# A new front for an eight-core mixer and MLP kernel, with five instead of seven hidden tiles computed separately in the first block

## The chip, the cores and the metric

The kernel runs on all eight cores of one Trainium2 chip. Every core works on 256 rows (two tiles of 128; for the mixer these are positions of its own four heads of the batch); nothing is exchanged between cores. The metric is the device time of the slowest core in microseconds (us), as the median of three runs. The engines are called by their short names: PE is TensorE (matrix multiplication), DVE is VectorE, ACT is ScalarE, POOL is GpSimd, SP is SyncE, which only issues transfers.

## The reference, cut to what matters

```python
x = x + tanh(g_xattn) * mixer(ctx, ctx, layernorm(x), ssm_kernel, D, head_dim=8)
x = x + tanh(g_ffn)  * ffn(layernorm(x), W1, B1, W2, B2, LN_G, LN_B)

# mixer: kv[i,j] = k_i * v_j; out_j = sum_i (causal_conv(kv[i,j], ssm_kernel) + D * kv[i,j]) * q_i
# ffn, six blocks: x = gelu(x @ W1[i].T + B1[i]) @ W2[i].T + B2[i] + x; x = layernorm(x) * G[i] + Bt[i] (not after the last)
```

x is (8, 256, 512) in float32, the hidden size of each block is 2048, that is 16 tiles of 128.

## The kernel before

**The front** is the mixer. A core has two tiles of rows, A and B. PE turns the context (`turn_context`, L472) and the normalised x (`turn_q`, L480); ACT spreads both out of PSUM; DVE (tile A) and POOL (tile B) form products of the context with itself (`near_pairs` L351, `far_pairs` L342). The convolution is a matrix product with a table of taps (`conv`, L508). Its results come in eight units (four for A, then four for B). For each unit DVE multiplies the convolution in PSUM with q into a buffer of eight terms (`products`, L883 to L890, three buffers in rotation), and the eight terms are added up (`add_up`): on POOL as a tree of three additions (L786 to L789), on DVE as one reduction (L898). `SUMMED_BY` says which engine takes which unit: POOL 0, 1, 4, 6, DVE 2, 3, 5, 7. `fold` (DVE, L906, and for B the copy L909; for A ACT copies, L731) adds the rows that overlap between neighbouring spans and writes `mixT`. PE turns that back (`turn_out`, L520), DVE adds it to x (`add_mix`, L916), and `norm` (L930 to L940) with a power computed on POOL (`variance_power`, L777, L778) gives the normalised rows `xn`, which PE turns again (`turn`, L532).

**The six blocks** are the MLP. A hidden tile t is computed in one of two ways. The first `plain(L)` tiles (7 in block 0, 3 later) are computed separately for A and B in full float32 from the raw weights (`up` with L554: four products of 128 columns for each of A and B, each of them two passes in the trace). The other tiles are computed for both at once, with weights and activations split into a high and a low part (L566, L567, L568: twelve products of 256 columns). The way back (`down`, L581 to L583) is three split products of 512 columns for each hidden tile and each of A and B. The high part of a weight is made by ACT (`split_hi`, L674), the low part by DVE or POOL (`split_lo`, L370). The low part of an activation is made by `hidden_lo` (L385), on POOL for the separate tiles of A in block 0.

**The order** is written out by hand. `steps(L)` gives PE its order: in block 0 the tiles of A come first; after the fifth of them (`MIX_OUT_AT = 4`) stand `down(0, A)` and then `turn_out(B)`; `turn` of B comes after more of A's `down` steps, and then the tiles of B. Each engine runs its own list in order, with semaphores between the lists. POOL's list is, before block 0: `pool_pairs(B, 0)`, sums 0 and 1, `pool_pairs(B, 1)`, the split of the first pair of W2 tiles (`EARLY_SPLITS[0]`), the power for norm A, sums 4 and 6, `hidden_lo` of A's tiles 0 and 1, the split `EARLY_SPLITS[1]`. SP issues the loads; `load_w1(0, 2)`, which tile 8 needs, waits until B's tile 3 has been computed, since it goes into the same buffer.

## Time and profile before

| | before |
|---|---|
| median of three runs | 341.61 us (341.43 to 341.72) |
| the profiled execution's own time | 341.98 us |
| its span on the slowest core (core 4) | 339.0 us |
| spans of the eight cores | 336.1 to 339.0 us |
| PE busy in the span | 317.0 us (94%) |
| DVE, ACT, POOL busy | 237.4, 193.0, 104.8 us |
| mean granted clock of PE, core 4 | 0.973 |

The span runs from the first to the last instruction of one core. The execution's own time is 2.98 us longer than the slowest span, and 0.37 us above the median of the runs. Busy shares are averages over the front, where all engines are needed, and the blocks, where PE is hardly ever idle. Matmuls are pipelined, so the duration shown for one is longer than the distance to the next. The granted clock is 1.0 at PE's level of 2.4 GHz and 0.5 at 1.2 GHz. In the timeline a line gives the start and the duration, and for a merged line the whole stretch; a bracket tells the idle time of the engine ahead of it and what ended it.

### The profile page before, as it was taken

The page shows a single profiled execution, that of the slowest core. Times are in us where ns is not written, and L with a number is a line of the kernel's source. Part 1 is how long each engine was busy: PE and PEld are TensorE (multiplying, and loading weights), DVE is VectorE, ACT ScalarE, POOL GpSimd, SP SyncE. Part 2 cuts the span into 40 slices and gives each one's busy share as a digit, 9 for nine tenths or more (in the row PEclk, how much of TensorE's full clock was granted, in tenths as well). Part 3 has the DMA queues.
Part 4 walks back from the last instruction along what each step waited for, and adds up shares of the span by engine and source line. Part 5 has one row for each costly group of instructions (what it writes and reads, how often), then busy time and mean ns, then how long its engine had stood idle before and what let it go on. Part 6 is the DMA issues. An engine that isn't in the chain of part 4 may idle for free.

```text
span 339.0 us, 5455 instructions; the slowest of 8 cores (336.1 to 339.0 us)
## 1 busy us (share of the span) xinstructions
PE 317.0 (94%) x1984; PEld 278.6 (82%) x1984; DVE 237.4 (70%) x389; ACT 193.0 (57%) x380; POOL 104.8 (31%) x119
## 2 busy tenths in 40 slices
PE   5596867999999999999999999999999999998995
PEld 5374667989888899889999889998898998897984
DVE  3669997786467969369974579773599754799411
ACT  3056041687527959059884179781499750797420
POOL 3478473400019300048000084000390000794000
PEclk9599895999999999999999999999999999999999
DMA  7991003477951599703799205998137894065001
GB/s 146 308 261 70 1 0 124 132 228 263 262 204 29 208 276 309 260 7 126 249 296 338 80 10 207 257 326 241 49 126 245 270 313 135 0 219 155 2 0 62
DMA packets 11289, 57.56 MB, mean 170 GB/s; under 512 B 1792, under 2 KB 1792, under 8 KB 5120
## 3 DMA queue, kind: packets, MB, share of 16 engines
q1 hardware_dynamic: 11232, 57.22, 53.3%
q8 instruction: 16, 0.26, 0.3%
q0 software_dynamic: 32, 0.00, 0.3%
q14 instruction: 9, 0.07, 0.1%
HBM read 56.70 MB, written 0.52 MB: 169 GB/s over the span
## 4 chain that ended last, share of the span: by engine, by line
PE 81%; DVE 9%; DMA 4%; issue 2%; POOL 1%; ACT 1%; POOLq 0%; DVEq 0%
PE ps L581 13%; PE ps L583 12%; PE ps L582 12%; PE ps L554 10%; PE ps L566 10%; PE ps L567 9%; PE ps L568 9%; PE ps L508 3%; DMA skip_sb<-skip 3%; DVE summed L898 2%; DMA w_raw<-w 2%; PE ps L532 1%; DVE w_lo L370 1%; DVE prod L883 1%; DVE prod L886 1%
## 5 line engine op out<-in xcount | busy, mean ns | idle before, releaser
L566 PE MATMUL ps<-xT_hi,w_hi 128*128 128x256 f32 x296 | 82.6, 279 | 1.5 <-DVE w_lo L370 1.1
L567 PE MATMUL ps<-xT_lo,w_hi 128*128 128x256 f32 x296 | 82.0, 277 | 0.0
L568 PE MATMUL ps<-xT_hi,w_lo 128*128 128x256 f32 x296 | 82.0, 277 | 0.0
L689 ACT ACTIVATE h_hi<-ps,b 128x256 fp32r<-128x256 f32 (+1 forms) x118 | 51.8, 439 | 51.0 <-PE ps L568 28.4
L566 PEld LDWEIGHTS ps<-xT_hi,w_hi 128*128 128x128 f32 x296 | 55.6, 188 | 6.9 <-issue 3.9
L777 POOL TENSOR_SCALAR var_eps<-mv 128x1 f32<-128x1 f32 x12 | 3.5, 291 | 185.1 <-DVE mv L931 185.1
L370 DVE TENSOR_TENSOR w_lo<-w_raw,w_hi 128x1024 fp32r<-128x1024 f32 x40 | 55.2, 1381 | 6.7 <-ACT w_hi L674 6.0
L567 PEld LDWEIGHTS ps<-xT_lo,w_hi 128*128 128x128 f32 x296 | 55.7, 188 | 2.6
L568 PEld LDWEIGHTS ps<-xT_hi,w_lo 128*128 128x128 f32 x296 | 55.6, 188 | 0.0
L385 DVE TENSOR_TENSOR h_lo<-ps,h_hi 128x256 fp32r<-128x256 f32 (+1 forms) x101 | 37.9, 379 | 22.9 <-ACT ps L690 22.8
L554 PEld LDWEIGHTS ps<-xT_full,w_raw 128*128 128x128 f32 x352 | 43.3, 197 | 3.6 <-issue 1.7
L554 PE MATMUL ps<-xT_full,w_raw 128*128 128x128 f32 x352 | 44.4, 283 | 0.4 <-DVE prod L890 0.4
L674 ACT ACTIVATE w_hi<-w_raw 128x1024 fp32r<-128x1024 f32 x40 | 42.8, 1071 | 2.4 <-DMA w_raw<-w 2.4
L690 ACT ACTIVATE ps<-ps,b 128x256 f32<-128x256 f32 (+1 forms) x101 | 42.8, 423 | 0.0
L581 PE MATMUL ps<-w_hi_a,h_hi 128*128 128x512 f32 x96 | 40.5, 422 | 0.9 <-DVE h_lo L385 0.9
L581 PE MATMUL ps<-w_hi_b,h_hi 128*128 128x512 f32 x96 | 38.2, 398 | 0.0
L582 PE MATMUL ps<-w_lo_a,h_hi 128*128 128x512 f32 x96 | 38.2, 398 | 0.0
L583 PE MATMUL ps<-w_hi_a,h_lo 128*128 128x512 f32 x96 | 38.0, 396 | 0.0
L583 PE MATMUL ps<-w_hi_b,h_lo 128*128 128x512 f32 x96 | 37.8, 393 | 0.0
L582 PE MATMUL ps<-w_lo_b,h_hi 128*128 128x512 f32 x96 | 37.5, 391 | 0.0
L370 DVE TENSOR_TENSOR w_lo_b<-w_raw,w_hi_b 128x1024 fp32r<-128x1024 f32 x24 | 30.4, 1266 | 9.0 <-ACT w_hi_b L674 8.4
L370 DVE TENSOR_TENSOR w_lo_a<-w_raw,w_hi_a 128x1024 fp32r<-128x1024 f32 x22 | 31.4, 1429 | 4.1 <-ACT w_hi_a L674 3.7
(91 smaller groups left out, 463.7 us busy)
## 6 DMA issues: line engine op xcount, KB each, us to landing
w_raw<-w SPq DMA_DIRECT2D x48, 1024.0 KB, 7.7
vec_b<-bias SPq DMA_DIRECT2D x6, 256.0 KB, 11.6
vec_gamma<-gamma SPq DMA_DIRECT2D x5, 256.0 KB, 9.0
vec_beta<-beta SPq DMA_DIRECT2D x5, 256.0 KB, 9.6
lags<-taps SPq DMA_DIRECT2D x4, 256.0 KB, 8.4
ca<-ctx_in SPq DMA_DIRECT2D x2, 256.0 KB, 6.1
y<-x SPq DMA_DIRECT2D x2, 256.0 KB, 8.3
mixed_out<-base SPq DMA_DIRECT2D x2, 256.0 KB, 2.1
```

The source lines that it names most:

```text
L370: eng.tensor_tensor(flat(lo), flat(raw), flat(hi).bitcast(F32), ALU.subtract).then_inc(w_lo_ready[split_engine(item)], 1)
L385: eng.tensor_tensor(h_lo[:, t, c], full, h_hi[:, t, c].bitcast(F32), ALU.subtract).then_inc(h_ready[lo_engine(L, t, who)], 1)
L554: last = pe.matmul(ps[:, bank, 0:P], w1_raw[:, (t // 4) % 2, t % 4, c * P:(c + 1) * P], xT_full[:, c, cols(who)], start=(c == 0), stop=(c ...
L566: pe.matmul(acc_h, hi, xT_hi[:, c, :], start=(c == 0), stop=False)
L567: pe.matmul(acc_h, hi, xT_lo[:, c, :], start=False, stop=False)
L568: last = pe.matmul(acc_h, lo, xT_hi[:, c, :], start=False, stop=(c == LC - 1))
L581: pe.matmul(acc, h_hi[:, t, rows], hi, start=(t == 0), stop=False)
L582: pe.matmul(acc, h_hi[:, t, rows], lo, start=False, stop=False)
L583: pe.matmul(acc, h_lo[:, t, rows], hi, start=False, stop=(t == NH - 1)).then_inc(down_done, 1)
L674: act.activation(flat(hi), flat(raw), ACT.Copy).then_inc(w_hi_ready, 1)
L689: act.activation(h_hi[:, t, c], source, ACT.Gelu, bias=bias)
L690: act.activation(into, source, ACT.Gelu, bias=bias).then_inc(gelu_done, 1)
```

## The change

All of it lies in the front and in block 0, apart from three small instructions of `norm`.

1. The eight sums go to POOL and DVE in alternation (POOL 0, 2, 4, 6, DVE 1, 3, 5, 7). DVE's sum is now the same tree of additions as POOL's. Both engines' last addition is cut in two, writes `mixT` directly, the overlapping rows into a second half of it, and `fold`, its copies and ACT's copies are gone.
2. `turn_out` is eight full matrix products against the identity (two for each of four column groups, accumulated) instead of four transposes; the second adds the overlap.
3. POOL's order: `pool_pairs(B, 0)`, sum 0, `pool_pairs(B, 1)`, sum 2, the power, sums 4 and 6, the split `EARLY_SPLITS[0]`, `hidden_lo` of tiles 0 and 1. `EARLY_SPLITS[1]` is made on DVE.
4. DVE's order: `norm(0, A)`, sum 5, products 6, products 7, sum 7, `EARLY_SPLITS[1]`, `add_mix(B)`; the additions of the skip term to the taps are spread between the products; the end of the first normalisation is on DVE.
5. `conv` uses more PSUM banks (`Y_BANKS`); the last q transposes stand inside the second convolution; `turn(0, A)` stands after all convolutions.
6. x comes ahead of the first taps on SP's queue; the small skip load is issued by ACT and not by POOL. Zero fills cover the gaps only.
7. PE does 9 idle products ahead of the first transposes and 14 behind them (before 5 and 3).
8. `plain(0)` is 5 and not 7; a split of W1's tiles 4 and 5 is added behind B's tile 0, and two splits stand behind joint tiles 5 and 6.

```diff
-        return 7 if L == 0 else 3
+        return 5 if L == 0 else 3
-    SUMMED_BY = ("pool", "pool", "dve", "dve", "pool", "dve", "pool", "dve")
+    SUMMED_BY = ("pool", "dve", "pool", "dve", "pool", "dve", "pool", "dve")
+    Y_BANKS = (0, 2, 6, 0, 4, 2, 0, 4)
-    FIRST_SPLITS = {(B, 1): [("w2", 4)], (B, 2): [("w1", 3)], (B, 3): [("w2", 5)], (B, 4): [("w2", 6)],
-                    (B, 5): [("w1", 4)], (B, 6): [("w2", 7)], (BOTH, 7): [("w1", 5)], (BOTH, 9): [("w1", 6)],
+    FIRST_SPLITS = {(B, 0): [("w1", 2)], (B, 1): [("w2", 4)], (B, 2): [("w1", 3)], (B, 3): [("w2", 5)],
+                    (B, 4): [("w2", 6)], (BOTH, 5): [("w1", 4)], (BOTH, 6): [("w2", 7)], (BOTH, 7): [("w1", 5)],
...
+        def last_sums(eng, unit, both):
             T, h, (lt0, lt1) = unit // 4, unit // 2 % 2, PIECES[unit % 2]
+            into = (T * LC + lt0) * P + h * NB * R
+            for over, first, count in ((0, 0, R), (1, R, SPAN - R)):
+                last = eng.tensor_tensor(free_view(mixT, over * NT * LC * P + into,
+                                                   [[(lt1 - lt0) * P, 2], [R, NB], [1, count]]),
+                                         free_view(both, first, [[NB * SPAN, 2], [SPAN, NB], [1, count]]),
+                                         free_view(both, ROW + first, [[NB * SPAN, 2], [SPAN, NB], [1, count]]), ALU.add)
+            return last
...
             def turn_out(T):
-                pe.wait_ge(mix_ready, 4 * (T + 1))
-                pe.wait_ge(mix_copied, 4 * (T + 1))
+                pe.wait_ge(gap_zero, 1)
+                for eng in ("pool", "dve"):
+                    pe.wait_ge(terms_summed[eng], SUMMED_BY[:4 * (T + 1)].count(eng))
...
                 for c in range(LC):
-                    last = pe.transpose(ps_o[:, c * P:(c + 1) * P], mixT[:, T, c, :], ident[:])
+                    for over in (0, 1):
+                        last = pe.matmul(ps_o[:, c * P:(c + 1) * P], mixT[:, over, T, c, :], ident[:],
+                                         start=(over == 0), stop=(over == 1))
...
             keep_warm(5)
+            keep_warm(4)
             turn_context(A)
-            keep_warm(3)
+            keep_warm(14)
             conv(A, 0, 0)
-            conv(A, 0, 3)
-            turn_q(A)
+            conv(A, 0, 3, before_last=lambda: turn_q(A))
...
-            conv(B, 1, 2, before_last=lambda: turn(0, A))
+            conv(B, 1, 2)
+            turn(0, A)
...
+            act.dma_start(skip_sb[:], bass.AP(tensor=skip.tensor, offset=0, ap=[[0, P], [1, HEADS]])
+                          ).then_inc(dma_skip, 16)
...
             pool_pairs(B, 0)
             add_up(0)
-            add_up(1)
             pool_pairs(B, 1)
-            split_lo(pool, EARLY_SPLITS[0])
+            add_up(2)
             variance_power(0, A)
             add_up(4)
             add_up(6)
+            split_lo(pool, EARLY_SPLITS[0])
             hidden_lo(pool, 0, 0, A)
             hidden_lo(pool, 0, 1, A)
-            split_lo(pool, EARLY_SPLITS[1])
...
             def add_up(unit):
                 dve.wait_ge(y_used, unit + 1)
-                dve.tensor_reduce(free_view(summed, unit * ROW, [[1, ROW]]),
-                                  free_view(prod, (unit % PROD_SLOTS) * BUF, [[1, ROW], [ROW, TERMS]]), AX_X, ALU.add
-                                  ).then_inc(terms_summed["dve"], 1)
+                at, half = (unit % PROD_SLOTS) * BUF, BUF // 2
+                link(dve.tensor_tensor(halves_dve[:], free_view(prod, at, [[1, half]]),
+                                       free_view(prod, at + half, [[1, half]]), ALU.add))
+                link(dve.tensor_tensor(halves_dve[:, 0:half // 2], halves_dve[:, 0:half // 2],
+                                       halves_dve[:, half // 2:], ALU.add))
+                last_sums(dve, unit, vec_both).then_inc(terms_summed["dve"], 1)
...
                 dve.wait_ge(power_ready, norm_no(L, X))
-                link(dve.scalar_tensor_tensor(out=tmp, in0=var, scalar=EPS, in1=power, op0=ALU.add, op1=ALU.mult))
-                link(dve.tensor_scalar(tmp2, tmp, power, -0.5, ALU.mult, ALU.mult))
-                link(dve.scalar_tensor_tensor(out=rstd, in0=tmp2, scalar=1.5, in1=power, op0=ALU.add, op1=ALU.mult))
+                link(dve.tensor_scalar(tmp, power, var_eps[:], power, ALU.mult, ALU.mult))
+                link(dve.tensor_scalar(tmp2, tmp, -0.5, 1.5, ALU.mult, ALU.add))
+                link(dve.tensor_scalar(rstd, tmp2, power, None, ALU.mult))
...
             products(0)
+            add_skip(1)
             products(1)
+            add_up(1)
             products(2)
-            add_up(2)
+            add_skip(2)
             products(3)
             add_up(3)
-            fold(0)
-            fold(1)
-            fold(2)
-            fold(3)
+            add_skip(3)
             dve.wait_ge(qT_ready, 2)
             products(4)
             add_mix(A)
             norm(0, A, lambda: products(5))
+            add_up(5)
             products(6)
-            add_up(5)
             products(7)
-            fold(4)
-            fold(5)
             add_up(7)
-            fold(6)
-            fold(7)
+            split_lo(dve, EARLY_SPLITS[1])
             add_mix(B)
```

## Rows read from the trace of the kernel before

**Rows 1.** Waits of PE over the whole span: waiter, releaser, us in total, times, longest.
```profile
PE ps L520 <- DVE mixT L906: 6.6, 2, 4.4
PE ps L566 <- DVE w_lo L370: 1.1, 2, 0.8
```

**Rows 2.** Windows: stretch, length, busy of PE, PEld, DVE, ACT, POOL, clock, DMA share, GB/s.
```profile
62.12:98.90 36.78, 36.00 (x242) 32.49 (x241) 24.54 (x38) 23.26 (x46) 2.04 (x4) 1.00 0.78 248
98.90:339.00 240.10, 235.03 (x1539) 208.92 (x1537) 166.13 (x251) 149.44 (x291) 65.16 (x57) 1.00 0.53 169
```

**Rows 3.** DMA issues from 2.5 to 3.0 us: tile, queue, count, size, us to landing.
```profile
ca<-ctx_in SPq DMA_DIRECT2D x1, 256.0 KB, 9.6
skip_sb<-skip POOLq DMA_DIRECT2D x1, 2.0 KB, 9.4
```

**Rows 4.** Timeline of DVE: start, duration, engine, line, operation, tiles, shapes, idle before and releaser.
```profile
13.22 0.69 DVE L858 BATCH_NORM_STATS2 st<-y 128x6 f32<-128x512 f32 x1
14.80 1.16 DVE L351 TENSOR_TENSOR pairs<-cT 128x192 f32<-128x192 f32 x4
...
18.66 0.43 DVE L883 TENSOR_TENSOR prod<-ps,qT 128x256 f32<-128x256 f32 x1 [2.49 <-ACT qT L632]
...
41.12 0.41 DVE L883 TENSOR_TENSOR prod<-ps,qT 128x256 f32<-128x256 f32 x1
...
42.57 2.59 DVE L898 TENSOR_REDUCE summed<-prod 128x176 f32<-128x1408 f32 x1
...
53.93 0.75 DVE L916 SCALAR_TENSOR_TENSOR y<-ps,gate_tanh,y 128x512 f32<-128x512 f32 x1 [1.23 <-PE ps L520]
...
58.38 0.62 DVE L940 TENSOR_SCALAR xn<-y,mv,ln 128x512 f32<-128x512 f32 x1
...
62.12 1.80 DVE L952 TENSOR_TENSOR xT_lo<-xT_full,xT_hi 128x512 fp32r<-128x512 f32 x1 [1.12 <-ACT xT_hi L709]
...
72.64 1.23 DVE L370 TENSOR_TENSOR w_lo<-w_raw,w_hi 128x1024 fp32r<-128x1024 f32 x1 [1.27 <-ACT w_hi L674]
```

**Rows 5.** Timeline of POOL.
```profile
42.73 1.69 POOL L786 TENSOR_TENSOR halves<-prod 128x704 f32<-128x704 f32 x1 [1.82 <-DVE prod L890]
...
46.04 0.87 POOL L385 TENSOR_TENSOR h_lo<-h_full,h_hi 128x128 fp32r<-128x128 f32 x2
46.87 2.36 POOL L370 TENSOR_TENSOR w_lo_a<-w_raw,w_hi_a 128x1024 fp32r<-128x1024 f32 x1
...
60.41 2.96 POOL L799 TENSOR_TENSOR base<-xn,vec_b 128x512 f32<-128x512 f32 x2
```

**Rows 6.** Timeline of PE.
```profile
12.45 4.78 PE L508 MATMUL ps<-pairs,lags 128*128 128x288 f32 x10 [6.12 <-DVE pairs L351]
...
17.93 5.08 PE L508 MATMUL ps<-pairs,lags 128*128 128x288 f32 x20
...
42.77 4.93 PE L554 MATMUL ps<-xT_full,w_raw 128*128 128x128 f32 x40 [0.38 <-DVE prod L890]
...
52.81 1.08 PE L520 MATMUL ps<-ident,mixT 128*128 128x128 f32 x4 [4.41 <-DVE mixT L906]
...
61.97 3.73 PE L554 MATMUL ps<-xT_full,w_raw 128*128 128x128 f32 x32
...
70.99 0.28 PE L566 MATMUL ps<-xT_hi,w_hi 128*128 128x256 f32 x1
...
72.37 0.40 PE L581 MATMUL ps<-w_hi_a,h_hi 128*128 128x512 f32 x1
72.60 0.40 PE L582 MATMUL ps<-w_lo_a,h_hi 128*128 128x512 f32 x1
...
74.01 0.36 PE L566 MATMUL ps<-xT_hi,w_hi 128*128 128x256 f32 x1 [0.78 <-DVE w_lo L370]
```

**Rows 7.** Windows of one microsecond around the wait for the second `turn_out`.
```profile
51.00:52.00 1.00, 0.00 (x0) 0.00 (x0) 1.00 (x1) 0.00 (x0) 0.00 (x0) 0.50 0.94 139
...
57.00:58.00 1.00, 1.00 (x9) 1.00 (x8) 0.47 (x2) 0.00 (x0) 1.00 (x3) 0.66 0.00 0
```

More of the change, by code:

```diff
@@ L141, in split_engine @@
     def split_engine(item):
-        if item in EARLY_SPLITS:
-            return "dve" if item[2] >= 2 else "pool"
+        if item == EARLY_SPLITS[0]:
+            return "pool"
         return "dve"
@@ L258, in mixer_mlp_kernel, with y_before @@
         ps = ctx.enter_context(nc.psum_tensor("ps", [P, 8, 512], F32))
-        Y_BANK, C_BANK, Q_BANK, O_BANK, S_BANK = 0, 4, 5, 6, 7
+        C_BANK, Q_BANK, O_BANK, S_BANK = 4, 5, 6, 7
         ps_o, ps_s = ps[:, O_BANK, :], ps[:, S_BANK, :]
-        T_BANK, T_BANK_DVE, ACC_BANKS = O_BANK, C_BANK, (S_BANK, Y_BANK)
-        def y_bank(unit):
-            return {4 * NT - 2: C_BANK, 4 * NT - 1: Y_BANK}.get(unit, Y_BANK + 2 * (unit % 2))
+        T_BANK, T_BANK_DVE, ACC_BANKS = O_BANK, C_BANK, (S_BANK, 0)
+        def y_before(unit):
+            return next((m for m in range(unit - 1, -1, -1) if Y_BANKS[m] == Y_BANKS[unit]), None)
         def bank_view(bank, offset, dims):
@@ L289, in mixer_mlp_kernel @@
         stats1 = sem("stats1")
+        power1 = sem("power1")
         rstd1 = sem("rstd1")
@@ L497, in conv @@
                     pe.wait_ge(lags_ready, 2 * T + h + 1)
-                if s == 0 and unit == 4 * NT - 2:
+                if s == 0 and y_before(unit) is not None:
+                    pe.wait_ge(y_used, y_before(unit) + 1)
+                elif s == 0 and Y_BANKS[unit] == C_BANK:
                     pe.wait_ge(cT_ready, NT)
                     pe.wait_ge(qT_ready, NT)
-                elif s == 0 and unit >= 2:
-                    pe.wait_ge(y_used, 4 * NT - 3 if unit == 4 * NT - 1 else unit - 1)
                 for mt in range(lt + 1):
@@ L507, in conv @@
                         pe.wait_ge(pairs_first, mt + 1)
-                    last = pe.matmul(ps[:, y_bank(unit) + s, 0:PAIRS],
+                    last = pe.matmul(ps[:, Y_BANKS[unit] + s, 0:PAIRS],
                                      lags[:, 2 * T + h, (lt - mt) * P:(lt - mt + 1) * P], pairs[:, 2 * T + h, mt, :],
@@ L727, in _ @@
                 split_hi(item)
-            for unit in range(4):
-                act.wait_ge(terms_summed[SUMMED_BY[unit]], sum_no(unit))
-                over = SPAN - R
-                act.activation(mix_rows(unit, over, R - over), sum_rows(unit, over, R - over), ACT.Copy
-                               ).then_inc(mix_copied, 1)
             act.wait_ge(dma_const, 48)
```

96 lines of the change are left out of this document (43 added, 53 removed).

## The prediction

> **What bounds the kernel now.** I read the waits of PE first. Behind the front PE hardly waits at all: in the windows it is busy for 235.0 of the last 240.1 us and 36.0 of the 36.78 us of block 0 from B's first tile on [rows 2]. What can be won lies ahead of that, where the longest waits are those for `mixT` ahead of the two `turn_out` (6.6 us together) [rows 1]. So the question is at what time, and with how much work left, PE becomes busy for good. Before, that is at 62.12 us on core 4, the slowest, with 36.8 us of block 0 to go. I follow the new order up to that point. Everything is reckoned on core 4's span of 339.0 us; the execution took 341.98 us, 0.37 above the median of the runs.
>
> **Part 1, up to `turn(0, A)`: a gain of about 5 us.** The context of B, fifth on SP's queue, is issued at 2.58 and lands 9.6 us later, at 12.2 [rows 3]. In the new order x of B is the fifth, so I take 12.2 for it. Behind it DVE has B's statistics (0.69 and 0.2) [rows 4], the pair products of A's second head (1.16 for four, 0.3 for the last) and the four one-column steps that end B's normalisation, for which I estimate 1.0: products(0) starts at 15.6, before at 18.66 [rows 4]. PE doesn't hold it up. The longer row of idle products (23 instead of 8) keeps PE busy until the first convolution, at about 10.3, and its clock should be up. Before, the first 10 passes took 4.78 us, and 20 later ones 5.08 [rows 6], so the first group now takes about 2.5, q is spread by 14.1. POOL's clearing and first sums have room.
>
> From 15.6 on DVE's list decides. Products of a unit take 1.45 us (41.12 to 42.57) [rows 4]. DVE's new tree: the 1024-column addition takes 1.23 us, four of 192 columns 1.16 [rows 4], so I estimate 0.85, 0.5, 0.25 and 0.15 for its 704, 352, 128 and 48 columns, with gaps 1.9, against 2.59 for the reduction. But a DVE instruction that reads both inputs from SBUF waits for a POOL instruction that reads SBUF: the subtraction of 512 columns at 62.12 shows 1.80 us, and it ends, at 63.9, half a microsecond after POOL's two additions that started at 60.41 and took 2.96 [rows 4, 5]. The reduction and the products from PSUM don't show this in the rows. The two trees now run at the same time, step by step in turn. The bounds for DVE's tree are 1.9 alone and 3.5 (each DVE step behind the rest of a POOL step); I take 3.4, since the POOL sum of the unit before starts just ahead of it. For POOL's tree, 42.73 to 46.04 is 3.3, with one more instruction 3.4 [rows 5]; the bounds are 3.4 and 5.3 and I take 4.7.
>
> 15.6 + 1.45 + 0.35 (skip) + 1.45 + 3.4 = 22.3 for the end of sum 1; + 1.45 + 0.6 (a skip addition that waits for POOL) = 24.4. Only then can B's first convolution start. PE then has 20 passes (4.9), `turn_out(A)`, 20 passes (4.9) and `turn`. `turn_out` is now 8 full products, that is 16 passes of 128 columns. One separate tile is 8 passes, and four tiles take 3.73 with the tail [rows 6], 0.9 each, so this is 1.8 in place of 0.45. 24.4 + 4.9 + 1.8 + 4.9 + 0.4 = 36.5, with ACT's copy 37.3 for the first tile of A. Before it was 42.77 [rows 6]. Here the change has won 5.5 us. The removed folds and ACT copies are in this; nothing waits for ACT.
>
> **Part 2, `down(0, A)`: the gain is gone.** DVE after `turn_out(A)` (31.2): `add_mix` 0.75, statistics 0.9, products(5) 1.45, three small steps 0.6, `xn` 0.6 and 0.6 of waiting for POOL's sum 4: 36.0. Then sum 5 stands ahead of products(6): + 2.3 + 1.45 = 39.7 (before 42.6). POOL can only then begin sum 6: 4.7, to 44.5. Now the moved split stands in POOL's list ahead of `hidden_lo`: 2.36 [rows 5], to 46.9; `hidden_lo` 0.45, to 47.3. Before, the split was done long ahead, and `hidden_lo` came directly at 46.04 [rows 5]. PE's list has `down(0, A)` ahead of `turn_out(B)`, and it needs both that split and that `hidden_lo`. So it starts at 47.4, as before (46.04 + 0.45 and a handover), although A's five tiles are done at 37.3 + 4.5 = 41.8. PE idles 5.6 us. Queued behind the wait are `turn_out(B)`, and with it DVE's `add_mix(B)` and norm of B. The second new split (`EARLY_SPLITS[1]`, 1.2 on DVE) wants to start within 0.2 us of POOL's; if DVE is first, POOL ends 1.2 later. I put 0.2 in for that.
>
> **Part 3, to B's tiles.** Before, `turn_out(B)` waited for the sums and folds until 52.81 [rows 6]. It now starts at 48.8, behind `down(0, A)`, but at the low clock: before, PE was idle from 48.4 to 52.81, the granted clock was 0.50 from 51 on and came back only at about 57.3 (0.66 in 57 to 58) [rows 7], 4.5 us after PE had resumed. With resumption at 47.4 I take 0.5 until 51.9: `down(0, A)` 1.4, 16 passes mostly at double price, end 52.1 (1.55 lost). Norm B: `add_mix` started at 53.93 and `xn` ended at 59.0 (58.38 + 0.62) [rows 4], 5.1 us; so `turn(B)` at 57.2. Before, PE had two tiles and five `down` steps as cover for this; now it has `down` 1 and 2 (1.4), so it idles about 3.7 us, and I take the clock to fall again. `turn` 0.9 and `down` 3, 4 (2.8) at double price, half of the first B tile too: B's tiles begin as if at 61.3 at full clock. Before: 62.12.
>
> **Part 4, the work left.** Before, 36.0 us of PE work from there. Two separate B tiles go (-1.8), two joint ones come (70.99 to 72.37, 1.38 each, +2.8) [rows 6]. A joint tile (1.38) is cheaper than two separate ones (1.8), but the share of A in those two had stood ahead of this point, and without it PE only waits longer for part 2. Two more `down` steps of A are left (three products, each 0.23 apart from the next [rows 6], +1.4). That makes 38.4. The wait of 0.78 ahead of tile 8 [rows 6] goes, since three and not one joint tiles now stand between. The load for it starts after B's tile 3; before, from there (four tiles from 61.97, 65.7) to tile 8 (74.01) it was 8.3 [rows 6], so from about 65.2 it is 73.5, and PE arrives at about 73.4. At ACT two splits more stand behind joint tiles; each has 2.1 us of PE work ahead of it.
>
> Sum: 61.3 + 38.4 = 99.7, against 62.12 + 36.78 = 98.9: +0.8, with the 0.2 of part 2 +1.0. The small steps of `norm` in the later blocks change by under 0.1 us each way; I take 0. Span 340.0, execution 343.0, **median 342.6**, 0.3% slower. A change of 0.2%, 0.7 us, is about what can be told from none here.
>
> **The skip load.** It took 9.4 us on POOL's queue [rows 3]. On ACT's queue it is issued at 2.3, in 128 tiny pieces. No row shows a load on that queue. Bounds are nothing and the 9.4; up to 7.6 it costs nothing, since DVE asks for it only at 9.9. I take it as hidden. The Trainium skill ("DMA: Bandwidth & Descriptors", section "Issuing engines are not separate DMA queues") says that loads started by different engines run on the same 16 DMA engines and interleave, and that only issue time is saved. By that rule the 9.4 would stay.
>
> **Rivals.** (a) The trees don't get in each other's way, or are offset: sum 1 ends 1.5 earlier, the wait of 0.6 and 0.6 goes, sum 5 0.4, sum 6 1.3; that is 4.0 earlier for `down(0, A)`, 338.6. For it: POOL's tree shows no lengthening beside DVE's products. Against: the 1.80 us row. (b) The clock stays up over the second, shorter wait: 2.2 us less, 340.4. For it: it is 3.7 and not 4.4 us. Against: the slowest of eight cores counts. (c) Slower for another reason: the skip load keeps its 9.4 us and lands at 11.7, PE runs dry after its 23 products and the first convolutions go at the low clock again (4.8 and not 2.5): q is spread at 18.3, products(0) 2.7 later, 345.3. It decides from a landing later than 9.9 on. (d) Errors of both signs cancel: within 0.2%, 341.6.
>
> **Chances.** The forecast as it stands, slower, with its own range 342.3 to 343.8: 0.34. (c): 0.12. (a): 0.22. (b): 0.14. (d): 0.18. Faster 0.36, same 0.18, slower 0.46. Range 338.3 to 344.6: it takes in most of (a) and the forecast with 1.2 for the split order, and leaves out (c).
>
> **What would show it.** Right: first A tile near 37, `down(0, A)` near 47 with POOL's `w_lo_a` directly ahead of `h_lo` as the releaser; `turn_out(B)` as 16 passes over 3 us; clock 0.5 twice between 44 and 62; no gap ahead of tile 8. Wrong in part 1: DVE tree steps under 1 us beside POOL's. Wrong in part 2: `down(0, A)` before 45. Wrong in part 3: B's tiles before 59 or after 63. If the first A tile comes after 40, part 1 has failed and (c) is near.

## The result: 349.1 us, 2.1% slower

The changed kernel takes 349.1 us (median of four runs, 348.11 to 349.28) against 341.67 us (341.43 to 342.34) for the kernel before on the same chip: ratio 1.0208, interval 1.0184 to 1.0233. The forecast was slower, 342.6 us with a range up to 344.6. The direction came out and the size did not: +7.4 us where +1.0 was forecast.

| | before | after |
|---|---|---|
| profiled execution | 341.98 us | 349.28 us |
| slowest span | 339.0 us (core 4) | 347.5 us (core 0) |
| spans of the eight cores | 336.1 to 339.0 us | 342.1 to 347.5 us |
| PE busy in the slowest span | 317.0 us (94%) | 324.9 us (94%) |
| first separate tile of A / first of B starts | 42.77 / 61.97 us | 38.12 / 63.34 us |
| from the first tile of block 1 to the end | 239.6 us (from 99.39) | 243.8 us (from 103.69) |

The waits of PE in the kernel after, core 0 (waiter, releaser, us in total, times, longest), against [rows 1]:

```profile
PE ps L592 <- POOL h_lo L394: 5.8, 1, 5.8
PE ps L592 <- DVE h_lo L394: 4.3, 6, 0.7
PE ps L543 <- DVE xn L943: 4.0, 1, 4.0
PE ps L516 <- issue: 2.1, 1, 2.1
```

The first and third are the two idle stretches that the prediction had, 5.6 and 3.7 us. The wait for `mixT` is gone. The second line is new: six short waits of up to 0.7 us for a small DVE instruction. No term of the prediction stood for them.

PE's timeline of the kernel after on core 0 (start, duration, engine, line, tiles, idle before and releaser), against [rows 6]:

```profile
10.03 2.11 PE L516 MATMUL ps<-pairs,lags 128*128 128x288 f32 x8
...
23.36 6.78 PE L516 MATMUL ps<-pairs,lags 128*128 128x288 f32 x20 [2.06 <-issue]
29.97 1.95 PE L530 MATMUL ps<-ident,mixT 128*128 128x128 f32 x16
...
38.12 4.93 PE L565 MATMUL ps<-xT_full,w_raw 128*128 128x128 f32 x40 [0.86 <-ACT xT_full L709]
48.88 0.77 PE L592 MATMUL ps<-w_hi_a,h_hi 128*128 128x512 f32 x1 [5.83 <-POOL h_lo L394]
...
50.30 3.62 PE L530 MATMUL ps<-ident,mixT 128*128 128x128 f32 x16
...
59.87 1.11 PE L543 MATMUL ps<-ident,xn 128*128 128x128 f32 x4 [3.97 <-DVE xn L943]
...
63.34 4.68 PE L565 MATMUL ps<-xT_full,w_raw 128*128 128x128 f32 x32
...
76.83 0.36 PE L577 MATMUL ps<-xT_hi,w_hi 128*128 128x256 f32 x1 [0.33 <-DVE w_lo L379]
```

The front is won nearly as forecast (first tile of A at 38.12 where 37.3 was forecast, on cores 2, 3, 4 and 6 at 35.7 to 36.1). PE then stands still until 48.88, and again until 59.87.

POOL's and DVE's timelines of the kernel after, core 0, (against [rows 4, 5]):

```profile
40.78 1.69 POOL L789 TENSOR_TENSOR halves<-prod 128x704 f32<-128x704 f32 x1 [1.81 <-DVE prod L900]
...
44.09 0.95 POOL L362 TENSOR_TENSOR mixT<-halves 128x128 f32<-128x128 f32 x2
45.00 2.34 POOL L379 TENSOR_TENSOR w_lo_a<-w_raw,w_hi_a 128x1024 fp32r<-128x1024 f32 x1
47.30 2.27 POOL L394 TENSOR_TENSOR h_lo<-h_full,h_hi 128x128 fp32r<-128x128 f32 x3
...
58.27 1.26 POOL L801 TENSOR_TENSOR base<-xn,vec_b 128x512 f32<-128x512 f32 x1
```
```profile
13.60 0.42 DVE L893 TENSOR_TENSOR prod<-ps,qT 128x256 f32<-128x256 f32 x1
...
17.55 1.73 DVE L909 TENSOR_TENSOR vec_both<-prod 128x704 f32<-128x704 f32 x1
19.31 1.14 DVE L911 TENSOR_TENSOR vec_both<-vec_both 128x352 f32<-128x352 f32 x1
20.48 0.69 DVE L362 TENSOR_TENSOR mixT<-vec_both 128x128 f32<-128x128 f32 x2
...
45.03 3.39 DVE L379 TENSOR_TENSOR w_lo_a<-w_raw,w_hi_a 128x1024 fp32r<-128x1024 f32 x1
...
58.26 1.55 DVE L943 TENSOR_SCALAR xn<-y,mv,ln 128x512 f32<-128x512 f32 x1
```

Three times one engine stands behind the other here: the trees at 17.55 (1.73 us for 704 columns, where another DVE tree's first step took 1.03); the two splits at 45.0, after which POOL's first `hidden_lo` takes 1.44 us and the next two 0.45 each (together 2.27); and `xn`, 1.55 us in place of 0.62, behind POOL's `base`, which began 0.01 us after it by the record.

**The sum, step by step.** Four places of the sum can be read off. B's four tiles of PE took 4.68 and not 3.73 us, so they begin "as if" at 63.34 + 0.95 = 64.3. The end of block 0 is set by the first tile of block 1, 4.30 later than before: 98.90 + 4.30 = 103.2.

| | forecast | measured | miss |
|---|---|---|---|
| B's tiles begin, as if at full clock | 61.3 | 64.3 | +3.0 |
| work of block 0 from there (with the 0.2 for the split order) | 38.6 | 38.9 | +0.3 |
| blocks 1 to 5 | 240.1 | 244.3 | +4.2 |
| span | 340.0 | 347.5 | +7.5 |

The larger half lies in the blocks 1 to 5. The only instructions that the change alters there are the three small steps of `norm`, which the prediction put at nothing (beyond that, gamma and beta lie in another buffer, `vec_both`; the run b below keeps that buffer and loses the waits).

On core 0 the four periods of a block from the first `xn` of B to the fifth are 4.4 us longer together (four times 0.9, and 0.8 more in one of them), and the last block isn't longer: before, it had waits of 0.9 and 0.4 us on core 4, now of 0.7 and 0.3. Core 3 doesn't have the 0.8. Its four periods are 3.6 us longer, and from its first tile of block 1 (99.14) to its end (342.1) it takes 243.0 us, 3.4 more than before.

**Where it goes in a block.** These are windows from the normalisation of B in block 1 to that in block 2 (stretch, length, busy of PE, PEld, DVE, ACT, POOL, clock, DMA share, GB/s), first before, core 4, then after, core 3, the core without other disturbance:

```profile
102.84:149.94 47.10, 47.01 (x310) 41.85 (x309) 33.85 (x53) 30.41 (x60) 11.71 (x11) 1.00 0.61 196
```
```profile
102.70:150.62 47.92, 47.17 (x309) 41.82 (x310) 35.18 (x52) 30.45 (x59) 10.63 (x11) 1.00 0.65 193
```

A block takes 0.82 us more at full clock in these two windows, and 0.9 by the mean of the four periods (188.05 us before, 191.62 on core 3 after). PE is idle 0.75 us and not 0.09, which is 0.66 of it. Another 0.18 is a `turn` that starts 0.41 and not 0.23 us behind the start of the matmul ahead of it; the overlapping durations of matmuls hide that. DVE is busy 1.3 us longer for the same work: it stands behind POOL. The rows around one `xn` of B in block 1, first before (core 4), then after (core 0):

```profile
101.61 0.56 POOL L778 TENSOR_TENSOR ln<-var_eps,half_power 128x1 f32<-128x1 f32 x1
102.20 0.16 DVE L937 SCALAR_TENSOR_TENSOR ln<-mv,ln 128x1 f32<-128x1 f32 x1 [0.80 <-POOL ln L778]
...
102.84 0.55 DVE L940 TENSOR_SCALAR xn<-base,mv,ln 128x512 f32<-128x512 f32 x1
102.97 0.74 POOL L385 TENSOR_TENSOR h_lo<-h_full,h_hi 128x128 fp32r<-128x128 f32 x1 [0.28 <-ACT h_full L690]
...
104.89 0.68 DVE L952 TENSOR_TENSOR xT_lo<-xT_full,xT_hi 128x512 fp32r<-128x512 f32 x1
105.02 1.68 POOL L804 TENSOR_TENSOR base<-xn,vec_gamma 128x512 f32<-128x512 f32 x1
```
```profile
105.91 0.56 POOL L781 TENSOR_TENSOR ln<-var_eps,half_power 128x1 f32<-128x1 f32 x1
...
106.50 0.27 DVE L940 TENSOR_SCALAR ln<-ln,var_eps 128x1 f32<-128x1 f32 x1 [0.80 <-POOL ln L781]
...
107.25 0.76 DVE L943 TENSOR_SCALAR xn<-base,mv,ln 128x512 f32<-128x512 f32 x1
107.27 0.46 POOL L394 TENSOR_TENSOR h_lo<-h_full,h_hi 128x128 fp32r<-128x128 f32 x1 [0.29 <-ACT h_full L702]
...
109.23 1.28 POOL L806 TENSOR_TENSOR base<-xn,vec_both 128x512 f32<-128x512 f32 x1
...
109.41 3.34 DVE L955 TENSOR_TENSOR xT_lo<-xT_full,xT_hi 128x512 fp32r<-128x512 f32 x2
...
113.09 0.47 PE L592 MATMUL ps<-w_hi_a,h_hi 128*128 128x512 f32 x1 [0.75 <-DVE h_lo L394]
```

Count from the start of the power, 101.61 and 105.91. POOL's `hidden_lo` comes 1.36 us after it in both, since ACT sets it. `xn` starts 1.23 after it before and 1.34 now, as the first of the three steps takes 0.27 and not 0.16. That is enough to change who goes first: before, POOL's `h_lo` was the one stretched (0.74 and not 0.46), now it is `xn` (0.76 and not 0.55). The `xn` that ends 0.3 us later lets POOL's product for `base` in ahead of DVE's `xT_lo`, the pair of them takes 3.34 us, `h_lo` of B comes late, and PE waits 0.75 us at 113.09.

The Trainium skill ("SBUF — State Buffer", section "SBUF: two separate sides") says that DVE, in a two-port mode or with two inputs from SBUF beside a POOL instruction that reads SBUF, shares one pair of ports with POOL as an exclusive lock: whichever starts first has it for its whole instruction, and the other blocks. The rows agree for both directions (0.46 to 0.74 and 0.55 to 0.76), except that the `xn` of 107.25 started 0.02 us ahead by its record and was the one stretched; that a delay of 0.11 us decides the holder in every one of five blocks is what the trace adds.

### The profile page after: what moved, and what is told of

It reads as the page before. It is cut to its first block, busy times and chain, and to the rows that moved or that the text cites. A ratio compares the mean times of both kernels' runs of the same rounds, so it can differ in the third digit from the quotient of the medians.

```text
span 347.5 us, 5544 instructions; the slowest of 8 cores (342.1 to 347.5 us)
## 1 busy us (share of the span) xinstructions
PE 324.9 (94%) x2030; PEld 285.8 (82%) x2030; DVE 244.0 (70%) x401; ACT 192.1 (55%) x373; POOL 98.3 (28%) x113
## 4 chain that ended last, share of the span: by engine, by line
PE 75%; DVE 14%; DMA 4%; POOL 3%; issue 1%; ACT 1%; POOLq 0%
PE ps L592 12%; PE ps L594 11%; PE ps L593 11%; PE ps L577 8%; PE ps L579 8%; PE ps L578 8%; PE ps L565 5%; PE ps L516 5%; DVE xT_lo L955 5%; DMA w_raw<-w 4%; DVE w_lo L379 2%; PE ps L599 2%; PE ps L543 2%; PE ps L530 2%; DVE w_lo_a L379 1%
## 5 line engine op out<-in xcount | busy, mean ns | idle before, releaser
L577 PE MATMUL ps<-xT_hi,w_hi 128*128 128x256 f32 x304 | 84.4, 278 | 0.6 <-DVE w_lo L379 0.6
L579 PE MATMUL ps<-xT_hi,w_lo 128*128 128x256 f32 x304 | 84.2, 277 | 0.0
L578 PE MATMUL ps<-xT_lo,w_hi 128*128 128x256 f32 x304 | 84.1, 277 | 0.0
L701 ACT ACTIVATE h_hi<-ps,b 128x256 fp32r<-128x256 f32 (+1 forms) x116 | 51.4, 443 | 45.5 <-PE ps L579 30.6
L577 PEld LDWEIGHTS ps<-xT_hi,w_hi 128*128 128x128 f32 x304 | 57.1, 188 | 4.6 <-issue 1.4
L578 PEld LDWEIGHTS ps<-xT_lo,w_hi 128*128 128x128 f32 x304 | 57.2, 188 | 3.0
L579 PEld LDWEIGHTS ps<-xT_hi,w_lo 128*128 128x128 f32 x304 | 57.1, 188 | 0.0
L686 ACT ACTIVATE w_hi<-w_raw 128x1024 fp32r<-128x1024 f32 x41 | 44.0, 1072 | 5.3 <-DMA w_raw<-w 5.2
L565 PEld LDWEIGHTS ps<-xT_full,w_raw 128*128 128x128 f32 x320 | 38.8, 196 | 3.6 <-issue 2.8
L565 PE MATMUL ps<-xT_full,w_raw 128*128 128x128 f32 x320 | 39.8, 282 | 0.9 <-ACT xT_full L709 0.9
L379 DVE TENSOR_TENSOR w_lo_a<-w_raw,w_hi_a 128x1024 fp32r<-128x1024 f32 x23 | 35.5, 1542 | 3.5 <-ACT w_hi_a L686 3.0
L379 DVE TENSOR_TENSOR w_lo_b<-w_raw,w_hi_b 128x1024 fp32r<-128x1024 f32 x24 | 29.3, 1222 | 6.3 <-ACT w_hi_b L686 5.5
## 6 DMA issues: line engine op xcount, KB each, us to landing
vec_both<-beta SPq DMA_DIRECT2D x5, 256.0 KB, 10.6
```

Source lines behind the costliest of these rows:

```text
L379: eng.tensor_tensor(flat(lo), flat(raw), flat(hi).bitcast(F32), ALU.subtract).then_inc(w_lo_ready[split_engine(item)], 1)
L565: last = pe.matmul(ps[:, bank, 0:P], w1_raw[:, (t // 4) % 2, t % 4, c * P:(c + 1) * P], xT_full[:, c, cols(who)], start=(c == 0), stop=(c ...
L577: pe.matmul(acc_h, hi, xT_hi[:, c, :], start=(c == 0), stop=False)
L578: pe.matmul(acc_h, hi, xT_lo[:, c, :], start=False, stop=False)
L579: last = pe.matmul(acc_h, lo, xT_hi[:, c, :], start=False, stop=(c == LC - 1))
L686: act.activation(flat(hi), flat(raw), ACT.Copy).then_inc(w_hi_ready, 1)
```

## The experiments

All but the run of the changed kernel itself were made on two other chips. There the clock is granted unevenly to the two dies, and the kernel before itself takes 359 to 361 us. So times of the slowest core don't compare edits well there. The number given is the median, over all executions of a kernel, of the median span of the four cores of its less slowed die, minus the same number of the kernel before in the same series ("die difference"); before stands at 342.8 to 345.1 us by series, and its single executions in a series lie up to 3.5 us apart (341.4 to 344.9 in the first), so a difference of about 1 us isn't clear of that spread. Beside it stand PE's waits for DVE's h_lo on the four cores of that die. The lower mean clock comes in stretches: core 1 of a_newnorm is granted 0.81 from 170 to 178 us. The changed kernel as a whole wasn't run on those chips.

| run | what it is | die difference | waits of PE for DVE's h_lo |
|---|---|---|---|
| a_newnorm, a2, a3 | before + new steps of norm | +4.7, +3.3, +3.3 | 3.7 us, 5 times |
| b_oldnorm, b2, b3 | after with the old steps | +7.5, +6.4, +7.2 | 0.2 to 0.8, once |
| c_early | after with the first early split where it was | +5.7 | 3.7, 5 times |
| d_both, d2 | b and c together | +2.6, +2.2 | up to 1.1, at most twice (d); 0.3 to 0.5, once (d2) |
| h_mixfirst | after with `turn_out(B)` ahead of `down(0, A)` | +3.6 | 3.7, 5 times |
| g_best, g3 | d with seven tiles and another order | -0.8, -2.0 | 0.3 to 0.9, once |
| i_delay | before + one more small step in norm | +11.8 | 2.9, 4 times |
| j_gate | a + a wait on POOL | +3.7 | 1.2 to 2.3, 4 times |
| l_aftergate | after + the same wait | +11.1 | 1.1 to 4.1 |
| k_best2 | g with that wait and a later power of B | +2.3 | 1.4 to 2.3, 4 times |
| n_two | a with two steps instead of three | -0.7 | 0.3 to 0.5, once |
| o_best3 | g with a later power of B | -1.6 | 0.3 to 0.5, once |

**a_newnorm: the new small steps alone.** The kernel before, with only this edit:

```diff
-link(dve.scalar_tensor_tensor(out=tmp, in0=var, scalar=EPS, in1=power, op0=ALU.add, op1=ALU.mult))
-link(dve.tensor_scalar(tmp2, tmp, power, -0.5, ALU.mult, ALU.mult))
-link(dve.scalar_tensor_tensor(out=rstd, in0=tmp2, scalar=1.5, in1=power, op0=ALU.add, op1=ALU.mult))
+link(dve.tensor_scalar(tmp, power, var_eps[:], power, ALU.mult, ALU.mult))
+link(dve.tensor_scalar(tmp2, tmp, -0.5, 1.5, ALU.mult, ALU.add))
+link(dve.tensor_scalar(rstd, tmp2, power, None, ALU.mult))
```

> The kernel before with nothing changed but the three small steps at the end of norm (the new form). Theory N (the new steps end up to 0.3 us later, so that in each of blocks 1 to 5 DVE loses a race for reading SBUF against POOL, and PE then waits 0.7 us for h_lo): each block takes 0.9 us longer, the whole 4.5 us more, about 346. Rival F (the later blocks are longer for a reason that comes with the new front, such as five tiles or the placement of tensors): no change, 341.6.

Measured, with both repeats: +3.3 to +4.7 us. The waits of PE on core 0 (columns as above):

```profile
PE ps L520 <- DVE mixT L906: 6.2, 2, 4.4
...
PE ps L581 <- DVE h_lo L385: 3.7, 5, 0.7
```

The first line is that of the kernel before; the second is the new line of the kernel after, and it has come with three instructions on one column each. This edit by itself is enough for the 3.4 us that blocks 1 to 5 take longer on core 3. Both repeats, one of them on the second chip, show it too. By the median of the other die, which is slowed more, the same kernel is 3.7, 4.2 and 0.2 us faster than before; in the first series that die was granted about 0.91 and not 0.89. So the price rests on the less slowed die and on the waits, and no run here gives it on an evenly clocked chip apart from the rest of the change.

**b_oldnorm: the changed kernel with the old steps** (the same diff, reversed, in the changed kernel).

> The changed kernel with the three old steps at the end of norm. Theory N: 4.5 us less than the changed kernel, about 344.5, and the distance of two blocks is 47.0 us as before and not 47.9. What is left over 341.6 is the front's. Rival F: no change, about 349.

Measured: the waits for h_lo fall to 0.2 to 0.8 us (3.7 to 4.3 in the changed kernel), but the kernel stays 6.4 to 7.5 us above before, where the expectation had left about 3 us to the front. On these chips the changed front costs more than on the first one: `down(0, A)` waits about 5 us for POOL on most cores (5.8 in the changed kernel), B's tiles begin at 61.9 to 65.2, and no run here takes the clock of these chips apart from the front. The norm is one of two causes, not the only one.

**c_early and d_both: the split that stands between sum 6 and `hidden_lo`.** c in the changed kernel, d with the old steps of norm as well:

```diff
             add_up(2)
+            split_lo(pool, EARLY_SPLITS[0])
             variance_power(0, A)
             add_up(4)
             add_up(6)
-            split_lo(pool, EARLY_SPLITS[0])
             hidden_lo(pool, 0, 0, A)
```

> The changed kernel with POOL's split of the first pair of W2 tiles back ahead of the power for norm A, where POOL idles. Theory S (the moved split stands between sum 6 and hidden_lo and so delays down(0, A) and turn_out(B) by all of its 2.4 us): turn_out(B) 2.4 us earlier, 346.5 or a little less if the clock falls less. Rival: the later start of the power or of sum 4 takes it back, under 1 us of gain.

> Both: the old three steps and the split back in its place. If N and S hold and are independent, 4.5 and 2.4 us less than the changed kernel: 342. Rivals as in the single runs.

Measured: in d the less slowed die comes to +2.2 and +2.6, 4.1 to 4.9 below b, where 2.4 was expected, and c to +5.7. PE's wait for POOL's h_lo falls from 5.0 to 1.8 or less (d) and from 5.8 to 2.5 (c), which is the 2.3 us of the split and 1.0 more: DVE's split now stands behind the first `hidden_lo` and no longer ahead of it. In c and the repeat of d `down(0, A)` begins at 45.5 to 47.1 and B's tiles at 57.0 to 60.2, against 48.0 to 49.5 and 61.9 to 64.0 in the repeat of b. So Part 2 of the prediction named the right instruction. And c against d shows the norm again: from B's first tile to the end 291.2 to 291.7 us in c, 287.4 to 288.1 in the repeat of d.

**h_mixfirst: `turn_out(B)` ahead of `down(0, A)`,** everything else as changed.

```diff
             if t >= lag:
                 order.append(("down", t - lag, A))
-            if L == 0 and t == MIX_OUT_AT:
-                order.append(("mix_out", 0, B))
```
```diff
+            if L == 0 and t == MIX_OUT_AT:
+                order.append(("mix_out", 0, B))
             if t >= lag:
                 order.append(("down", t - lag, A))
```

> The changed kernel with one step moved in PE's order: turn_out(B) ahead of down(0, A). Theory S (turn_out(B) waits only because it is queued behind a down step that POOL holds up): it starts when sum 6 is there, near 45 instead of 50.3 on the slowest core; but then down 0 to 2 cover the norm of B, so B's tiles start 3 to 5 us earlier: 344 to 346. Rival: the norm of B or the low clock eats it, under 2 us of gain.

Measured: `turn_out(B)` starts at 43.5 to 48.0 and not at 50.2 to 52.2 (b3 on the same chip), B's tiles at 57.0 and not at 63.7 by the middle of the four cores, 6.7 earlier, of which 1.7 was there at A's first tile already. The die is at +3.6, though the new steps of norm with their 3.7 us of waits are still in it. What queues behind a wait on PE costs as much as the wait: `add_mix(B)` and norm B have nothing to do with the split for which `down(0, A)` waits.

**g_best: the new front in a better order.** d with seven separate tiles again, `MIX_OUT_AT = 6` and `down` of A behind it, both early splits on POOL ahead of the first power, and the second skip addition ahead of DVE's first tree.

> What the experiments so far point to: old steps of norm, both W2 splits on POOL ahead of the power, seven tiles, all of A's tiles and then turn_out(B) ahead of A's down steps, and the skip term of B's first head added ahead of DVE's first sum. If PE's idle time ahead of down(0, A) was the front's whole loss, turn_out(B) comes at about 44.5, with A's seven tiles as cover, B's tiles start near 53 instead of 62, and the whole is 334 to 337. If the start of B's tiles is bound by something else (the trees on DVE and POOL, the norm of B), 339 to 342.

Measured: -0.8 and -2.0 us by the less slowed die, so the higher of the two expected ranges. It is the first version with the new front that isn't slower than before. In it B's tiles begin at 56.5 to 59.7. A wait of 2.0 us for POOL's h_lo is left at 53.3 (core 4 of the repeat), since `hidden_lo` of tile 3 stands behind the power of B, for which POOL waits 4.5 us.

**i_delay: is it the form of the steps or the moment at which `xn` starts?** The kernel before, old steps, with one more whose result is overwritten:

```diff
+link(dve.tensor_scalar(tmp, power, -0.5, 1.5, ALU.mult, ALU.add))
 link(dve.scalar_tensor_tensor(out=tmp, in0=var, scalar=EPS, in1=power, op0=ALU.add, op1=ALU.mult))
```

> The kernel before with one more small DVE step (a tensor_scalar on one column, its result overwritten by the next) between the power and the three old steps of norm: nothing new is used and the three old steps keep their form. Theory 'start time': what costs 0.95 us a block is that xn starts a little later after the power than before, so that POOL's hidden_lo is first at SBUF, xn ends later, and POOL's first base product gets in ahead of DVE's xT_lo. Then this kernel, where xn starts some 0.2 us later, shows the same: PE waits of 0.7 for h_lo in each of blocks 1 to 5 (3.7 us together in a core), xn at 0.75 instead of 0.55, two xT_lo as one stretch of over 3 us, and the less disturbed die 3.3 to 4.8 us above before. Rival 'form': the new instructions themselves (reading var_eps, three tensor_scalar) cost it; then the waits stay at their 0.9 of before and the die is up by 5 times 0.2 or less, at most 1.0 us.

Measured: +11.8 us, more than the start-time theory had asked for, and far from the 1.0 of the rival. DVE and POOL on core 1:

```profile
97.68 0.56 POOL L778 TENSOR_TENSOR ln<-var_eps,half_power 128x1 f32<-128x1 f32 x1
...
99.04 0.46 POOL L385 TENSOR_TENSOR h_lo<-h_full,h_hi 128x128 fp32r<-128x128 f32 x1 [0.28 <-ACT h_full L690]
99.06 0.46 DVE L940 SCALAR_TENSOR_TENSOR ln<-ln 128x1 f32<-128x1 f32 x1
99.46 1.26 POOL L803 TENSOR_TENSOR vec_beta<-vec_beta,vec_b 128x512 f32<-128x512 f32 x1
99.55 1.45 DVE L941 TENSOR_SCALAR xn<-base,mv,ln 128x512 f32<-128x512 f32 x1
...
101.06 0.66 PE L532 MATMUL ps<-ident,xn 128*128 128x128 f32 x4 [1.22 <-DVE xn L941]
```

The window of its block, columns as above:

```profile
99.55:150.61 51.06, 49.10 (x310) 43.71 (x308) 36.00 (x55) 30.79 (x59) 9.61 (x12) 0.95 0.58 181
```

The added step takes 0.15 us, and `xn` starts 1.87 us behind the power's start instead of 1.23: now even the last one-column step (0.46 and not 0.16) stands behind POOL's h_lo, and `xn` behind POOL's next instruction too, 1.45 us. PE waits 1.2 us for `turn` and 0.7 for h_lo in a block: idle 51.06 - 49.10 = 1.96. The form of the steps is out as the cause.

**n_two: the new form with an earlier start.** The new steps without the middle one, so that the correction of the power is not made:

```diff
-link(dve.tensor_scalar(tmp2, tmp, -0.5, 1.5, ALU.mult, ALU.add))
-link(dve.tensor_scalar(rstd, tmp2, power, None, ALU.mult))
+link(dve.tensor_scalar(rstd, tmp, power, None, ALU.mult))
```

> The kernel before with the new form of norm's small steps, but only two of them: tmp = power * var_eps * power, and rstd = tmp * power (the correction -0.5 x + 1.5 between them is left out). The new operand and form stay, and xn starts about 0.1 us earlier after the power than in the kernel before (0.27 + 0.21 + gaps, some 0.55, against 0.64) and 0.2 earlier than with all three. Theory 'start time': xn gets SBUF ahead of POOL's hidden_lo again, takes 0.55, the five waits of 0.7 for h_lo are gone (at most 1 of them), PE idles under 0.15 us a block, and the less disturbed die is within 1 us of before. Rival 'form': the waits and the 3 to 5 us stay.

Measured: -0.7 us, `xn` starts 1.15 behind the power's start, takes 0.55 us, and POOL's h_lo is stretched again (0.66). Core 6:

```profile
98.50 0.56 POOL L778 TENSOR_TENSOR ln<-var_eps,half_power 128x1 f32<-128x1 f32 x1
...
99.65 0.55 DVE L939 TENSOR_SCALAR xn<-base,mv,ln 128x512 f32<-128x512 f32 x1
99.85 0.66 POOL L385 TENSOR_TENSOR h_lo<-h_full,h_hi 128x128 fp32r<-128x128 f32 x1 [0.28 <-ACT h_full L690]
```

and the window of its block, as above:

```profile
99.65:148.86 49.21, 49.13 (x309) 44.08 (x308) 33.84 (x50) 30.68 (x60) 11.68 (x11) 0.93 0.61 187
```

PE idles 0.08 us of it. Four kernels now stand in a row. `xn` starts 1.15, 1.23, 1.34 and 1.87 us after the power's start (n_two, before, after, i_delay), POOL's h_lo 1.35 to 1.36 in all four, and PE idles 0.08, 0.09, 0.75 and 1.96 us in a block. With the old form in i_delay slower and the new form in n_two no slower than before, the start of `xn` is what decides.

**j_gate, l_aftergate, k_best2: forcing the order.** From block 1 on POOL's work for `base` waits until DVE has made `xT_lo` of B; in j with the new steps in the kernel before, in l in the whole changed kernel, in k in g (with the power of B moved as in o):

```diff
 pool.wait_ge(xn_ready, norm_no(L, X))
+if L and X == A:
+    pool.wait_ge(xT_lo_ready, norm_no(L, B))
```

> The kernel before with the new steps of norm, and with one wait added on POOL: from block 1 on its addition of beta and its first base product of a block start only when DVE has made xT_lo of B. Theory 'start time and order': the lost time comes only from POOL's base product standing ahead of xT_lo, so with the order forced the waits of 0.7 for h_lo go, xT_lo of B ends some 1.5 us earlier and the less disturbed die is within 1 us of before (a delay of 0.3 in xn alone stays, which PE covers partly). Rival: the later xn itself sets PE back by 0.7 a block; then the waits stay and the die stays 3 to 5 us above before.

> The changed kernel as a whole with only that wait added on POOL. Theory: the five waits for h_lo (3.7 us) go and with them 3.5 to 4.7 us; the less disturbed die comes to 2.5 to 4 us above before instead of the 7 to 8 which the changed kernel would show there, and the distance from upB to the end falls from 282 to about 278. Rival (the lost time sits in PE's extra work and the clock, not in that order): the distance stays at 282.

> The new front with the old steps of norm, seven separate tiles, both early splits on POOL ahead of the first power and turn_out(B) ahead of down(0, A), with two further edits: POOL's wait for xT_lo of B, and the power of norm(0, B) behind hidden_lo of A's tiles 3 and 4 and not ahead of them. Theory: without the wait of 2.06 us for h_lo of tile 3, B's tiles begin 1 us earlier than in the run without these edits (56.5 to 55.5), and the less disturbed die is 3 us below before. Rival: the later power delays norm B by as much, and nothing is won against that run (2 us below before).

Measured: the order is as asked for. In j the two `xT_lo` take 0.68 and 0.69 us, and the wait of 0.75 at their place is gone. But the time isn't: +3.7, +11.1 and +2.3 us. POOL's four instructions for `base` take 2.16, 2.16, 2.27 and 2.15 us, where the kernel before had 1.68, 1.62, 2.27 and 2.16, and they end 4.0 us later, counted from `turn`. They now lie beside two more of DVE's splits, which take 1.97 and 2.31 us where before has 1.21 each. On core 1 of j PE waits later in the block:

```profile
111.48 2.15 POOL L807 TENSOR_TENSOR base<-base,vec_beta 128x512 f32<-128x512 f32 x1
112.41 2.31 DVE L370 TENSOR_TENSOR w_lo_b<-w_raw,w_hi_b 128x1024 fp32r<-128x1024 f32 x1
...
115.20 0.52 PE L581 MATMUL ps<-w_hi_a,h_hi 128*128 128x512 f32 x1 [0.25 <-DVE h_lo L385]
```

So the expectation that only the exchanged order matters has fallen. The order of POOL's product and `xT_lo` is how the late `xn` reaches PE, but holding POOL back only moves the collision. In k, which has the old steps, PE idles 0.35 to 0.71 us a block on the cores of the less slowed die, where g has 0.08.

**o_best3: g with the power of B behind `hidden_lo` of A's tiles 3 and 4.**

```diff
-                    if L == 0 and t == 2:
+                    if L == 0 and t == 5:
                         variance_power(L, B)
```

> The new front with the old steps of norm, seven separate tiles, both early splits on POOL ahead of the first power and turn_out(B) ahead of down(0, A), and with the power of norm(0, B) behind hidden_lo of A's tiles 3 and 4 on POOL; no wait added. The earlier run without that last edit had a PE wait of 2.0 us for h_lo of tile 3 (at 53.3) and POOL idle for 4.5 us ahead of that power. Theory: POOL makes those tiles in that idle time, the wait of 2.0 goes, B's tiles begin 1 to 2 us earlier (near 55 to 56), no wait for h_lo in later blocks, and the less disturbed die is 2 to 4 us below before. Rival: PE only waits longer for xn of B instead, and it stays 1 to 2 us below.

Measured: -1.6 us, within what g gave (-0.8 and -2.0). The wait of 2.0 for POOL's h_lo is gone, and PE waits for `xn` 4.2 us in two pieces instead of 2.2 in one; B's tiles begin at 57.5 to 58.5. The rival had it: the wait moved to the next thing in line. The medians over the slowest core are 355.1 and 356.3 for g and 356.6 us for o, against 360.2 to 360.4 for before; but a_newnorm and n_two stand at 355.4 to 361.4 and 357.3 by this measure too, so the 1 to 2 us of the less slowed die are the most that these runs support as won, and whether it holds on an evenly clocked chip was not measured.

## Why the forecast missed, point by point

**Part 1 held in most terms, and came out 0.8 us late on core 0 by two errors of opposite sign.** Products(0) began at 13.60, not 15.6, because x of B had landed by 10.6 and not by 12.2; the first convolutions went at full clock as reckoned (8 passes in 2.11). A wait of 0.34 for PE, a skip addition of 0.57, somewhat longer products and a tree 0.2 longer took 1.0 of these 2.0 back. The trees do get in each other's way: sum 1 took 3.6 us (3.4 forecast), sum 6 on POOL 4.3 (4.7). Rival (a) falls with the 1.73 and 1.14 us rows. PE got the taps at 23.36 (24.4 forecast). What was missing is the clock: on core 0 the convolution behind that gap of 2.06 took 6.78 and not 4.9. In the window 25 to 27 the granted clock was 0.50 (1.2 GHz). That took more than the 1.0 that was left; on cores 3 and 6 the same passes took 5.09, and there A's first tile came at 35.7 and 36.0. The wait ahead of them was 2.04 to 2.06 us on the three cores that then fell to the low clock (0, 5 and 7), but also 2.05 on core 1, which kept the full clock. Before, the cores differed by 2.9 us in span, now by 5.4.

```profile
25.00:27.00 2.00, 2.00 (x6) 1.43 (x5) 1.97 (x2) 0.18 (x1) 1.84 (x3) 0.50 1.08 315
63.00:64.00 1.00, 1.00 (x6) 0.90 (x5) 0.24 (x1) 0.00 (x0) 0.00 (x0) 0.50 0.90 279
```

(Windows of the kernel after, core 0, columns as above.) The same convolution on core 3:

```profile
22.63 5.09 PE L516 MATMUL ps<-pairs,lags 128*128 128x288 f32 x20 [1.57 <-issue]
```

**Part 2 had the mechanism and a mis-sized term.** `down(0, A)` was to start at 47.4 and started at 48.88. Of these 1.5 us, 0.5 were there when POOL's split began (45.00, forecast 44.5), mainly since `turn_out(A)` came at 29.97 and not at 29.3. The other 1.0 is the mis-sized term, the 0.2 us for the two splits that want to start at once: the text named 1.2 if DVE comes first. POOL came first, and it still cost 1.0: DVE's split took 3.39 us behind POOL's, to 48.42, and POOL's first h_lo stood behind that, 1.44 us and not 0.46. The text had asked only who goes first, not that the h_lo behind them waits for the second one as well. On cores 3, 4 and 6, which kept the full clock in Part 1, `down(0, A)` began at 46.5 to 46.9, ahead of the forecast, with the same 1.44 in it: there the earlier x hid the missed collision, which is luck.

**Part 3 carried that on and added 1.5.** `turn(B)` at 59.87 against 57.2: 1.5 from Part 2, 0.3 from more low clock in `turn_out(B)` (16 passes in 3.62), and 0.8 in norm B, where `xn` took 1.55 and not 0.62 us beside POOL's `base`. It is the same kind of collision as the one that decides the later blocks. The clock fell twice, as forecast (rival (b) falls), and stayed low into B's tiles for longer: 0.95 us where 0.4 had been taken (half a tile). By the prediction's own sign (B's tiles after 63) this part failed on core 0. On core 3 `turn(B)` came at 56.85 and B's tiles as if at 60.3, 1.0 ahead of the forecast. Of the 4.0 us between the two cores, 2.4 were there when `turn_out(A)` began (27.55 against 29.97: 0.7 from a later start of the convolution, 1.7 from its low clock), and the rest came with the longer stay at the low clock afterwards. So the +3.0 of the table is what the low clock and that later start made of the front on the slowest core. Core 3 alone would flatter the change, though: before, the fastest core began block 1 at 96.41 and the slowest at 99.39, now they do at 99.14 and 103.69. Front and block 0 together lose 2.7 us from fastest to fastest and 4.3 from slowest to slowest, where +1.0 was forecast.

**Part 4: block 0 held, with 0.3 us missing.** The five tiles cost the work that was reckoned (38.9 against 38.6), which includes a wait of 0.33 ahead of tile 8 that was said to go. Its load started at 68.06 and not at 65.2, since B's tile 3 was that late.

**Part 4: the later blocks are the step that failed:** "The small steps of `norm` in the later blocks change by under 0.1 us each way; I take 0." The durations were nearly right (0.27 + 0.15 + 0.21 against 0.16 + 0.21 + 0.16, 0.10 more), and the conclusion was wrong. The 0.11 us stood between two engines that shared a port and came 0.13 us apart (102.84 and 102.97). Its price was 0.9 us a block: 3.4 us in all on core 3, and 3.4 of the +4.2 on core 0, whose other 0.8 stays open (below). That the steps cost it is shown by a_newnorm and by c against d, that they do so through the later start of `xn` by i_delay and n_two. The prediction had used this very mechanism, DVE behind POOL, for the trees, and read `xn` and h_lo of the blocks nowhere.

**Rival (c)** (the skip load keeps its 9.4 us) fell: 

```profile
skip_sb<-skip ACTq DMA_DIRECT2D x1, 2.0 KB, 4.6
```

It took 4.6 us from ACT's queue [rows 3], and the skip addition ran at 9.13. By the rule from the Trainium skill which the prediction quoted ("DMA: Bandwidth & Descriptors", section "Issuing engines are not separate DMA queues") only issue time is saved. The row shows 4.8 us less (3.6 to 5.8 on the eight cores, before 6.4 to 10.1), but its neighbours on the DMA engines changed as well, so it doesn't say which of the two did it.

**What stays open.** One further wait of 0.56 at 178.33, in the one period of core 0 that is 0.8 us longer than the others, has no cause that I can name. How much of the +7.5 of b on the other chips is the front and how much the lower clock of these chips wasn't separated. Five instead of seven separate tiles was never run by itself: g goes back to seven together with several other edits, and that the work of block 0 came out as reckoned (+0.3) is all that speaks for the count made there. Why one core fell to the low clock behind a wait of 2.06 us and another didn't behind 2.05 isn't shown either.

## What to carry to other kernels

Where two engines share a port, read not only how long a small instruction takes but what the other engine starts within a few tenths of it: here 0.11 us in front of `xn` cost 0.9 us a block, eight times its size, and the row that warned of it was POOL's h_lo at 0.74 us instead of 0.46. An edit that repeats in every block is tried alone first. A stretch won ahead of a wait is worth nothing until the instruction that the wait is for has moved too; then ask what is queued behind the waiting instruction (here `turn_out(B)`, put first, brought B's tiles about 5 us forward).
